# Latent attention and feed-forward layer on eight cores: shared latents as attention values, value weights applied after the softmax, first exponentials moved beside the last projection

**Trace summary.** The page is one execution under the profiler, slowest core; times in us unless marked ns, Lnnn a source line. Parts: engine busy times, 40 slices in busy tenths (PEclk is TensorE's granted clock), DMA queues, the critical chain, the costliest instruction groups (busy, mean ns, idle before and its releaser), DMA issues.

```text
span 589.4 us, 10335 instructions; the slowest of 8 cores (581.0 to 589.4 us)
## 1 busy us (share of the span) xinstructions
PE 485.5 (82%) x4032; PEld 258.0 (44%) x4032; DVE 318.0 (54%) x574; ACT 331.1 (56%) x362; POOL 23.9 (4%) x58
## 2 busy tenths in 40 slices
PE   0345859597999999999999998948999999999974
PEld 0222534232555555555555555423444444444431
DVE  3738983254444444444444442483768557676643
ACT  1326574836999999999999999110202102112022
POOL 3230000015000000000000000000000000000000
PEclk9999687777999999999999999979999999999988
DMA  8997710009999980000000004521323341123111
GB/s 254 253 248 264 222 64 1 1 1 143 166 180 180 171 142 10 11 11 10 11 10 11 11 10 152 187 73 37 118 61 144 96 118 73 36 79 100 38 71 71
DMA packets 35168, 56.57 MB, mean 96 GB/s; under 512 B 26800, under 2 KB 26800, under 8 KB 31024
## 3 DMA queue, kind: packets, MB, share of 16 engines
q1 hardware_dynamic: 30688, 39.86, 22.3%
q0 software_dynamic: 4432, 16.06, 16.4%
HBM read 57.29 MB, written 8.39 MB: 111 GB/s over the span
## 4 chain that ended last, share of the span: by engine, by line
ACT 42%; PE 41%; DMA 6%; DVE 6%; issue 3%; DVEq 0%; SPq 0%; ACTq 0%
ACT eS L790 38%; PE psF L636 18%; PE psW L613 8%; DMA xtmp<-x_full 6%; PE psA L443 3%; PE psP L429 2%; PE psX L478 2%; PE psB L450 2%; DVE st L868 1%; PE psF L649 1%; PE psF L646 1%; ACT slab L708 1%; PE psW L627 1%; ACT lnb L719 1%; PE psS L552 1%
## 5 line engine op out<-in xcount | busy, mean ns | idle before, releaser
L790 ACT ACTIVATE eS<-psS 128x1536 bf16<-128x1536 f32 x171 | 230.5, 1517 | 6.2 <-PE psS L552 6.1
L552 PE MATMUL psS<-QX,cT 128*128 128x512 bf16 x512 | 141.8, 386 | 15.0 <-ACT eS L790 14.8
L636 PE MATMUL psF<-Wt,lnT 128*128 128x512 bf16 x512 | 118.0, 386 | 3.8 <-DVE xr L1082 3.8
L575 PEld LDWEIGHTS psO<-V,eS 128*128 128x128 bf16 x2048 | 88.8, 98 | 45.5 <-issue 1.6
L575 PE MATMUL psO<-V,eS 128*128 128x65 bf16 x2048 | 96.4, 193 | 0.8 <-ACT eS L790 0.8
L636 PEld LDWEIGHTS psF<-Wt,lnT 128*128 128x128 bf16 x512 | 50.5, 99 | 65.1 <-issue 8.0
L429 PE MATMUL psP<-ident_b,lnb 128*128 128x128 bf16 x256 | 24.3, 271 | 46.3 <-DVE lnb L883 34.2
L552 PEld LDWEIGHTS psS<-QX,cT 128*128 128x128 bf16 x512 | 37.8, 98 | 54.8 <-ACT eS L790 28.9
L613 PE MATMUL psW<-wo_b,woL 128*128 128x512 bf16 x224 | 49.5, 379 | 4.0 <-ACT a_sb L820 3.9
L868 DVE BATCH_NORM_STATS2 st<-xtmp 128x6 f32<-128x512 f32 x64 | 39.5, 679 | 21.1 <-DMA xtmp<-x_full 21.1
L927 DVE CAST QX<-psO 64x512 bf16<-64x512 f32 x30 | 20.5, 683 | 55.2 <-PE psO L535 55.2
(11 more groups left out here) (111 smaller groups left out, 400.0 us busy)
## 6 DMA issues: line engine op xcount, KB each, us to landing
xtmp<-x_full SPq DMA_DIRECT2D x16, 1024.0 KB, 11.7
Wt<-wt POOLq DMA_DIRECT2D x16, 512.0 KB, 52.9
xr<-x_full SPq DMA_DIRECT2D x8, 1024.0 KB, 6.1
out<-xr SPq DMA_DIRECT2D x7, 1024.0 KB, 3.9
wo_b<-wo POOLq DMA_DIRECT2D x1, 4096.0 KB, 31.0
wqkva_b<-wqkva POOLq DMA_DIRECT2D x1, 1024.0 KB, 15.6
out<-xr SPq DMA_DIRECT2D x4, 256.0 KB, 2.2
agw_b<-agw POOLq DMA_DIRECT2D x1, 544.0 KB, 74.8
```

The costliest lines, as they stand in the source:

```text
L552: mm = te.matmul(psS[e % NS][:, j * 512:(j + 1) * 512], cT[:, kt * 128:(kt + 1) * 128], QX[i % 3][:, :], start=True, stop=True)
L575: mm = te.matmul(psO[i % 2][:, t * 65:(t + 1) * 65], eS[e % NE][:, j * 512 + t * 128:j * 512 + (t + 1) * 128], Vsb[kt][:, h * 65:(h + 1) * ...
L636: te.matmul(psF[:, c * 512:(c + 1) * 512], lnT2[q % 2][:, t * 128:(t + 1) * 128], Wt_sb[t][:, c * 512:(c + 1) * 512], start=(t == 0), stop ...
L790: ac.activation(eS[e % NE][:, 0:n], psS[e % NS][:, 0:n], AF.Exp, scale=SCALE).then_inc(a_exp, 1)._wait_ge(t_S, e + 1)
```

**Starting point.**

| | us |
|---|---|
| time, median of 3 (591.05 to 595.31) | 594.93 |
| profiled execution, own time | 590.92 |
| profiled execution, span of the slowest core | 589.4 |
| TensorE matmul busy in the span | 485.5 (82%) |
| ScalarE busy | 331.1 (56%) |
| VectorE busy | 318.0 (54%) |
| the chain that ended last: ScalarE / TensorE / DMA / VectorE | 42% / 41% / 6% / 6% |

**Reference program.**

```
def attn(x):                                   # x: layer-normed, [4, 2048, 2048]
    q   = rms_norm(x @ wq_a) @ wq_b            # 16 heads of 64 (nope) + 64 (rope)
    ckv = x @ wkv_a                            # 64 latents + 64 rope keys, shared by heads
    kv  = rms_norm(ckv[..., :64]) @ wkv_b      # per head: 64 of key, 64 of value
    q_pe, k_pe = rope(q_pe), rope(ckv[..., 64:])
    p   = softmax([q_nope, q_pe] @ [k_nope, k_pe].T * 128**-0.5)
    return (p @ value).reshape(...) @ wo       # value = rms_norm(latents) @ wkv_b[value part]
x = x + layernorm(attn(layernorm(x)))
x = x + layernorm(ffn(layernorm(x)))           # 2048x2048 plus a top-2-of-8 low-rank update
```

**Patch.** Heads no longer have values of their own in the attention. `attend` uses the normed latents themselves, brought to rows by four small matmuls a group (`latents_back`) and one copy into `cK`, with a column of ones. The 64 outputs of a head are then still latents; after the pair of heads was turned by the DMA, one matmul a pair with a block-diagonal `wv_b` applies the value weights of both heads, and VectorE copies the result back to `woL`: 16 matmuls of 512 columns and 16 copies (15 within the attention, one beside the third stage's start).

Around the last group the order is new: the first query is made before the last projection, the first four exponentials use one score buffer, and `project_b(3)`, `squares(3)`, `latents_back(3)` stand between the first scores. The third group's `project_a` goes behind the transposes of tile 12, and `project_b` behind those of tile 13. ScalarE norms five row tiles instead of three (6, 7, 10, 11, 14), each one tile earlier in its list, ahead of the copies of the tile before. The two matmuls that make a later query stand after key tiles 3 and 7 instead of 4 and 9.

```diff
-ACT_NORM = (6, 10, 14)
+ACT_NORM = (6, 7, 10, 11, 14)
...
+        def buf(e):
+            return 0 if e < NG0 else (e + 1) % NS        # NG0 = 4
...
-            def values(rt):
-                te.wait_ge(v_ct, rt // GR + 1)
-                for half in range(2):
-                    te.matmul(psX[k % 2][:, :], cT[0:64, rt * 128:(rt + 1) * 128],
-                              wkvbv_b[:, half * 512:(half + 1) * 512], start=True,
-                              stop=True).then_inc(t_X, 1)
+            def latents_back(g, ps):
+                te.wait_ge(v_ct, g + 1)
+                for j in range(GR):
+                    rt = g * GR + j
+                    mm = te.matmul(ps[:, j * 64:(j + 1) * 64], cT[0:64, rt * 128:(rt + 1) * 128],
+                                   ident_b[0:64, 0:64], start=True, stop=True)
+                mm.then_inc(t_X, 1)
...
-            first_query(0)
-            first_query(1)
-            project_a(RT_F // GR - 1)
-            values(RT_F - 2 * GR + 2)
-            project_b(RT_F // GR - 1)
-            values(RT_F - 2 * GR + 3)
+            first_query(0, psP[0][:, 0:512], psP[0][:, 512:1024])
+            latents_back(2, psX[1])
+            first_query(1, psP[1][:, 512:1024], psX[0][:, :])
+            project_a(3)
...
+            def value_pair(pi, ps, queries):
+                c, p = divmod(pi, NH // 2)
+                te.wait_ge(d_ob[pi % NOB], 16 * (pi // NOB + 1))
+                te.wait_ge(v_qx, queries)
+                te.matmul(ps, wv_b[:, p * 128:(p + 1) * 128], woL[p][:, c * 512:(c + 1) * 512],
+                          start=True, stop=True).then_inc(t_V, 1)
...
-                                       Vsb[kt][:, h * 65:(h + 1) * 65], start=(kt == 0 and t == 0),
+                                       cK[:, kt * 65:(kt + 1) * 65], start=(kt == 0 and t == 0),
...
-                    if kt == 4 and i + 2 < 2 * NH:
+                    if kt == (3 if i >= 1 else 13) and i + 2 < 2 * NH:
                         query_a(i + 2)
-                    if kt == 9 and i + 2 < 2 * NH:
+                    if kt == (7 if i >= 1 else 15) and i + 2 < 2 * NH:
                         query_b(i + 2)
+                    if kt == 11 and i >= 3 and i % 2 == 1:
+                        value_pair((i - 3) // 2, psO[(i + 1) % 2][:, :], min(i + 3, 2 * NH))
...
             scores(0)
-            squares(RT_F // GR - 1)
...
-            values(RT_F - GR)
+            te.wait_ge(v_cK, 1)
+            squares(3, psX[1])
+            project_b(3, range(0, RT_F // 2))
+            scores(1)
+            project_b(3, range(RT_F // 2, RT_F))
+            scores(2)
+            te.wait_ge(x_X, N_X + 1)
+            latents_back(3, psX[1])
+            attend(0)
+            scores(3)
+            attend(1)
...
@@ ScalarE
-                if rt in ACT_NORM:
-                    norm(rt)
+                if rt + 1 in ACT_NORM:
+                    norm(rt + 1)
                 slab_out(rt)
...
-                if rt >= 2 * GR:
-                    values_out(rt - 2 * GR)
+                if g >= 1 and rt % GR == 2:
+                    latents_out(g - 1)
...
@@ VectorE
+            def value_out(pi, ps):
+                c, p = divmod(pi, NH // 2)
+                ve.wait_ge(t_V, pi + 1)
+                ve.tensor_copy(woL[p][:, c * 512:(c + 1) * 512], ps).then_inc(v_V, 1)
...
                 if i + 2 < 2 * NH:
                     query(i + 2, psO[(i + 1) % 2], psO[(i + 1) % 2])
+                if i >= 3 and i % 2 == 1:
+                    value_out((i - 3) // 2, psO[(i + 1) % 2][:, :])
```

More of the change, by code:

```diff
@@ L33 @@
 EPS_RMS = 1e-6
+NG0 = 4
 GR = 4
@@ L42 @@
 NLN = 4
-ACT_NORM = (6, 10, 14)
[L44 to L55, removed]
+ACT_NORM = (6, 7, 10, 11, 14)
+X_USES = [("R", 0), ("M", 0), ("M", 1), ("R", 1), ("C", 0), ("R", 2), ("C", 1)]
 X_AT = {use: k for k, use in enumerate(X_USES)}
+N_X = len(X_USES)
 def _yarn_cos_sin(seq_len=SEQ, dim=64):
@@ L177, in build_full @@
         kmem = Stretch(nc, qmem.at, SB_HI)
-        b0 = kmem.at
+        wv_b = kmem.take("wv_b", [128, NH * 64])
+        b1 = kmem.at
         cT = kmem.take("cT", [128, SEQ])
-        Vsb = [kmem.take(f"V{rt}", [128, 1040]) for rt in range(RT_F)]
+        cK = kmem.take("cK", [128, RT_F * 65])
+        kmem.take("spare", [128, 14500])
         amem = Stretch(nc, kmem.at, SB_HI)
@@ L199, in build_full @@
         one = Stretch(nc, d0, SB_HI)
-        wkvbv_b = one.take("wkvbv_b", [64, NH * 64])
         sq = one.take("sq", [128, 512], F32)
@@ L213, in build_full @@
         slab = [one.take(f"slab{i}", [128, RT_F * 512]) for i in range(2)]
-        two = Stretch(nc, a0, b0)
+        two = Stretch(nc, a0, qmem.at)
         xr = [two.take(f"xr{i}", [128, D], F32) for i in range(2)]
-        three = Stretch(nc, b0, d0)
+        three = Stretch(nc, b1, d0)
         xr += [three.take(f"xr{i}", [128, D], F32) for i in range(2, NX)]
@@ L261, in build_full @@
         d_small, d_rope, d_wq = sem("d_small"), sem("d_rope"), sem("d_wq")
-        d_wqk, d_wkvbv, d_ident = sem("d_wqk"), sem("d_wkvbv"), sem("d_ident")
+        d_wqk, d_wv, d_ident = sem("d_wqk"), sem("d_wv"), sem("d_ident")
         d_rows, d_wqkva = sem("d_rows"), sem("d_wqkva")
@@ L278, in build_full @@
         t_PA, t_PB, t_X, x_X = sem("t_PA"), sem("t_PB"), sem("t_X"), sem("x_X")
-        v_kp, v_ct, v_VL = sem("v_kp"), sem("v_ct"), sem("v_VL")
+        v_kp, v_ct, v_cK = sem("v_kp"), sem("v_ct"), sem("v_cK")
+        t_V, v_V = sem("t_V"), sem("v_V")
         p_row = sem("p_row")
@@ L292, in build_full @@
         as_ = Ev(ST, nc, "a_self")
+        cK3 = cK[:, :].rearrange("p (t c) -> p t c", c=65)
         wq3 = wqbaug_b[0:64, 0:NH * 192].rearrange("p (h c) -> p h c", c=192)
@@ L395, in _pool @@
             pl.dma_start(out=sink_b[:, :], in_=sink_d[:, :]).then_inc(d_rope, 16)
-            pl.dma_start(out=wkvbv_b[:, :], in_=wkvbv_d[:, :]).then_inc(d_wkvbv, 16)
             pl.wait_ge(v_stat, 6)
             pl.dma_start(out=wqbaug_b[0:64, 0:NH * 192], in_=wqbaug_d[:, :]).then_inc(d_wq, 16)
-            for rt in range(RT_F):
-                pl.memset(Vsb[rt][:, :].rearrange("p (h c) -> p h c", c=65)[:, :, 64:65],
-                          1.0).then_inc(p_V1, 1)
+            pl.memset(cK3[:, :, 64:65], 1.0).then_inc(p_V1, 1)
+            pl.memset(wv_b[:, :], 0.0).then_inc(p_V1, 1)
+            pl.wait_ge(p_V1, 2)
             pl.memset(ones_b[:, :], 1.0).then_inc(p_row, 1)
@@ L409, in _pool @@
             pl.wait_ge(t_PB, RT_F // GR)
+            for ph in range(2):
+                pl.dma_start(
+                    out=wv_b[ph * 64:(ph + 1) * 64, :].rearrange("p (a c) -> p a c", c=128)[
+                        :, :, ph * 64:(ph + 1) * 64],
+                    in_=wkvbv_d.rearrange("p (a b c) -> p b a c", b=2, c=64)[:, ph, :, :]).then_inc(d_wv, 16)
             pl.dma_start(out=wo_b[:, :].rearrange("p (t c) -> p t c", c=D),
@@ L446, in project_a, with project_b @@
                 mm.then_inc(t_PA, 1)
-            def project_b(g):
-                for t in range(RT_F):
+            def project_b(g, tiles=range(RT_F)):
+                for t in tiles:
                     mm = te.matmul(psB[:, :], wqkva_b[:, t * 256 + 128:(t + 1) * 256],
@@ L452, in project_b, with squares @@
                                    stop=(t == RT_F - 1), skip_group_check=True)
-                mm.then_inc(t_PB, 1)
+                    if t == RT_F - 1:
+                        mm.then_inc(t_PB, 1)
             def wait_x(k):
-                if 2 <= k < N_XA + 2:
+                if k >= 2:
                     te.wait_ge(x_X, k - 1)
[L459 to L463, removed]
+            def squares(g, ps):
                 if g == 0:
@@ L466, in squares @@
                 te.wait_ge(a_sq, g + 1)
-                wait_x(k)
-                te.matmul(psX[k % 2][:, :], blk_f[:, :], sq[:, :], start=True,
-                          stop=True).then_inc(t_X, 1)
-            def values(rt):
-                if rt == 0:
-                    te.wait_ge(d_wkvbv, 16)
-                te.wait_ge(v_ct, rt // GR + 1)
-                for half in range(2):
-                    k = X_AT["V", rt, half]
-                    wait_x(k)
-                    te.matmul(psX[k % 2][:, :], cT[0:64, rt * 128:(rt + 1) * 128],
-                              wkvbv_b[:, half * 512:(half + 1) * 512], start=True,
-                              stop=True).then_inc(t_X, 1)
+                te.matmul(ps[:, :], blk_f[:, :], sq[:, :], start=True, stop=True).then_inc(t_X, 1)
+            def latents_back(g, ps):
[5 more added lines that the diff above has]
+                mm.then_inc(t_X, 1)
             def merge_qk(half):
@@ L492, in merge_qk, with first_query @@
                 mm.then_inc(t_X, 1)
-            def first_query(h):
-                te.matmul(psP[h][:, 0:512], wqbaug_b[:, h * 192:h * 192 + 128], rqT[:, 0:512],
+            def first_query(h, ps_a, ps_b):
```

(155 more changed lines are left out.)

**Predicted.** The prediction saw TensorE and ScalarE handing tiles over in program order until about 149 us, then nearly gapless ScalarE exponentials; 594.9 us minus 20 for the earlier start plus 1 for added value work gave 575 us, range 566 to 584.

**Outcome.** Change in run time: +1.9%.

The changed kernel takes 604.38 us (603.22 to 605.33) beside 592.99 us for the kernel before (590.53 to 595.31): a ratio of 1.0192, 95% interval 1.0135 to 1.0249. It is about 11 us slower, where 20 us less were forecast.

A forecast was written before the change was run, and what follows sets the result against it.

The forecast's parts named there:

- about 20 us sooner: Start of the attention: the steady run of ScalarE's exponentials was to begin about 20 us earlier than in the kernel before.
- The matmuls for the values, 10.7 us and 6.9 us of waits: TensorE behind 90 us: 25 value matmuls take 10.7 us, with 6.9 us of waits before them; both were to go.
- the transposes' 3.4 us for the norms: TensorE's transposes wait 3.4 us for ScalarE's norms; norming a tile ahead was to give 2 us back.
- I allow 1 us: During the attention: 15 added value matmuls and 15 VectorE copies were to cost 1 us.
- 15 matmuls of 382 ns against 14.5 us of spare TensorE time: Attention: added value matmuls take at most 5.7 us of the 14.5 us TensorE has to spare before the scores.
- the copies against VectorE's room: Attention: 15 copies of about 0.7 us were to fit on VectorE, which has room.
- The way to no gain that was named: Attention: value matmuls waiting for the query two ahead, 1.3 us every second unit, would starve ScalarE by 20 us: 595 us.

**Why the prediction was wrong.**

**The main cause.** The change turned a DMA that nobody waited for into the input of a matmul in the middle of TensorE's list. A pair of heads is turned (transposed) by a DMA right after its second head is done, and its value matmul is due some 12 us later (with the loads spread out, the first turn was issued at 139.2 us and its matmul ran at 151.6); but while the weights of the third stage load, the turn takes 18.2 to 18.8 us. TensorE stood 20.8 us before three such matmuls and came back at its lower clock, and ScalarE, which paces the attention, was idle for 24.8 us at those three places for lack of scores. With the first value matmuls moved later, from unit 3 on to units 9 to 15 (a unit is one head and 512 queries), the kernel took 580.5 us instead of 604.4; with them left in place and the weights loaded one piece a unit, 580.7 us. That is 24 us either way, more than the whole of the start's gain.

**The start, "about 20 us sooner": right, and a little too high.** The first exponential starts 17.9 us sooner (132.1 to 114.2 us), and the lead is still 18.3 us at the thirteenth (156.6 to 138.3 us), before the first long wait. The matmuls for the values, 10.7 us and 6.9 us of waits between 90 and 160 us, became 1.0 us of small matmuls without a wait; the transposes' 3.4 us for the norms became 1.8 us for the slab copies. How the 17.9 us divide between the values, the norms and the new order was not tried.

**The value work, "I allow 1 us": the step that failed.** For the work that comes into the attention the sum set 15 matmuls of 382 ns against 14.5 us of spare TensorE time, and the copies against VectorE's room. That prices what the instructions take, not what they wait for: spare time is spread over 215 us, 0.1 us to an exponential (14.5 / 161), and an engine that takes its list in order spends a wait at once, with everything behind it. The DMA that makes the matmul's input had no term in the sum, and it cost 24 of the kernel's 604 us. With a turn already there, the work costs 3.5 us (577.0 us with the value matmuls and their copies left out, 580.5 with them late), so even that term was small by 2.5 us.

**The way to no gain that was named: right place, wrong wait.** The prediction's way to 595 us was a value matmul that waits for the query two ahead. It did wait for it, eight times, 4.3 us in all and at most 0.6 us at once; with the turns out of the way those waits remained (5.3 us), and the kernel was 2% faster than before. The wait that cost stands one line above it in the same function, for the DMA.

**It stood in the profile.** For the kernel before, the view of DMA issues gives 3.3 us for a turn, as a median of 16:

```profile
woL<-Ob SPq DMA_TRANSPOSE x16, 3.3
```

In the same trace the four turns issued between 157 and 201 us took 17.1 to 17.8 us, while the weights kept the DMA engines busy (179 GB/s in that stretch); in the changed kernel, spreading the loads out brought the first turns down to 3.1 to 4.8 us. The median hid them, and nothing waited, so no view of waits named them. The Trainium skill (DMA: Bandwidth & Descriptors, section Queues, rings and completion order) says that each DMA engine goes round between the queues that have work, a packet at a time; a small transfer beside a long one would then be slowed all along and not only at its start. The traces agree as far as they go: 17 to 19 us beside the bulk load, 3.1 to 4.8 us beside loads in pieces. No run here shows the order of single packets.

**The sum.** On the profiled executions: -17.9 us for the start, +31.3 us for the run of exponentials (24.9 of it gone when the value matmuls come late and no turn is waited for; 4.1 more without any value work; 2.3 stay), +1.0 us behind them, +14.4 us of span. The forecast's own sum, 594.9 - 20 + 1, is 575.9 and was written as 575.

**What to carry to other kernels.**

When a change gives a transfer a new reader, price the transfer where the reader will want it, from the issues in that stretch of time and not from the median of all; a transfer that nobody waits for shows no cost until somebody does. On an engine that works in program order, put such a reader further behind the issue than the transfer takes at its slowest in that stretch, or pace the bulk loads that slow it. Spare time of an engine just behind the bottleneck absorbs work, but not one long wait.

**What the runs showed of the hardware.**

In the kernel before and the changed one, a turn of a pair takes 2.4 to 5.1 us when it is issued after 205 us, with the weights in or nearly so, and 17.1 to 18.8 us while they load at some 170 to 180 GB/s.

Behind a long wait TensorE's clock was low. Windows of the changed kernel; the columns are stretch, length, busy time (instructions) of TensorE, its weight loads, VectorE, ScalarE and GpSimd, granted clock, DMA share, GB/s:

```profile
154.00:158.00 4.00, 0.00 (x0) 0.00 (x0) 0.00 (x0) 0.00 (x0) 0.00 (x0) 0.66 1.04 165
158.00:160.00 2.00, 1.80 (x7) 0.72 (x8) 0.69 (x1) 0.00 (x0) 0.00 (x0) 0.50 1.06 147
160.00:162.00 2.00, 2.00 (x20) 1.16 (x19) 0.00 (x0) 1.45 (x1) 0.00 (x0) 0.50 1.06 170
162.00:164.00 2.00, 2.00 (x31) 1.28 (x30) 0.80 (x3) 1.96 (x2) 0.00 (x0) 0.98 1.01 168
```

TensorE sat idle from about 151 us; when its work comes back at 158 us the granted clock is 0.50, the lower level (1.2 GHz), until about 162 us. It was the same behind the other two waits (0.50 from 182 to 184 us and from 204 to 208 us). The Trainium skill (TensorE: Matmul & The Clock Gate, Part 1) gives these two levels and the lower one for an idle engine; the trace agrees with 0.50.

Three scores take 1.47 us at the lower level and 0.81 us right after it, at full clock (timeline: start, length, what):

```profile
160.53 1.47 PE L572 MATMUL psS<-QX,cT 128*128 128x512 bf16 x3
162.29 0.81 PE L572 MATMUL psS<-QX,cT 128*128 128x512 bf16 x3
```

ScalarE was idle for 8.06, 8.24 and 6.45 us before the first exponential behind each wait and for another 0.5 to 1.1 us before the next ones, 24.8 us in all. That is 4.0 us more than TensorE's 20.8 us, or an estimated 1.3 us a wait at most for the lower clock; how much of it is the clock's was not tried.
